# Routing a pair of tiles in 20 slots, with the first page table cut into four parts

### What does this kernel compute?

```python
def step(h, u_t):
    h = jnp.tanh(h @ A.T + u_t)
    return (h, h)

xn = layernorm(x, ln_w, ln_b)
u = xn @ Ws.T + bs + xn @ Wi.T + bi
_, H = jax.lax.scan(step, h0, u)                   # 256 steps in sequence
gate = sigmoid(xn @ Wg.T + bg)
x1 = layernorm(x + (H @ Wo.T + bo) * gate + x)     # no weights

scores = softmax(x1 @ gate_w.T)                    # 8 experts
_, idx = top_k(scores + gate_b, 2)
w = scores at idx
y = sum over the two experts e of w_e * ((silu((x1 @ w1[e] + b1[e]) * (x1 @ w3[e] + b3[e]))) @ w2[e] + b2[e])
z = the same form with the shared weights sw1, sw3, sw2
out = layernorm(x1 + y + z)
```

### Which lines change?

Routing of a pair takes slots 46 to 66 after the start of its second tile, where it took 46 to 78; tile 9 (and its pair) has an entry of its own that ends one slot earlier. Tiles 11, 13 and 15 keep their slots. Scattering of a pair starts with its row weights, at the rates of before. `table` becomes four functions: for the first phase they stand 67, 72, 75 and 78 slots after tile 9 begins (slots 211, 216, 219 and 222; all of it was in slot 222), for the second all in one slot as before. The reciprocal root of the middle normalization has one step of first order and then one of higher order, together with the guess 8 instructions in 3 slots, where there were 10 in 4. The row weights use instructions over both choices at once, 4 where there were 8.

```diff
@@ -1,6 +1,7 @@
 import concourse.bass as bass
 from concourse import mybir
 from contextlib import ExitStack
+from functools import partial
 
 
 def rnn_gate_moe_block(nc, x, Ws, bs, Wi, bi, Wo, bo, Wg, bg, ln_w, ln_b, A,
@@ -43,24 +44,27 @@
 
 
     AT = dict(load=-56, in_stats=-44, in_rstd=-42, in_scale=-34, in_norm=-23, xnT=-18, xnT_out=-16, gate=-14, gate_out=-12, u=-4,
-              ho=16, og=19, ogT=21, x1=23, mid_stats=25, mid_root0=26, mid_root1=27, mid_root2=28, mid_root3=29,
+              ho=16, og=19, ogT=21, x1=23, mid_stats=25, mid_root0=26, mid_root1=27, mid_root2=28,
               mid_norm0=31, mid_norm1=33, second=34, x1T=36, x1T_out=38, logits=42, logits_out=43, shared=39)
 
 
     AT_OWN = {
         0: dict(AT, xnT=-19, xnT_out=-17, u=-10, gate=0, gate_out=2),
         1: dict(AT, in_norm=-17, xnT=-12, xnT_out=-11, u=-9, gate=-7, gate_out=-6),
-        14: dict(AT, x1=23, mid_stats=24, mid_root0=25, mid_root1=25, mid_root2=26, mid_root3=26, mid_norm0=27, mid_norm1=28,
+        14: dict(AT, x1=23, mid_stats=24, mid_root0=25, mid_root1=25, mid_root2=26, mid_norm0=27, mid_norm1=28,
                  second=29, x1T=29, x1T_out=30, logits=33, logits_out=33),
-        15: dict(AT, og=18, ogT=19, x1=20, mid_stats=20, mid_root0=21, mid_root1=21, mid_root2=22, mid_root3=22, mid_norm0=23,
+        15: dict(AT, og=18, ogT=19, x1=20, mid_stats=20, mid_root0=21, mid_root1=21, mid_root2=22, mid_norm0=23,
                  mid_norm1=24, second=24, x1T=25, x1T_out=26, logits=28, logits_out=28)}
 
     GROUPS = [(0, 1), (2, 3), (4, 5), (6, 7), (8, 9), (10, 11), (12, 13), (14, 15)]
-    ROUTE = dict(top=46, tanh=49, exp=51, score=54, best=56, take=60, choose=64, rank=73, place=75, weigh=77, count=77, table=78, scatter=77)
+    ROUTE = dict(top=46, tanh=48, exp=49, score=51, best=53, take=55, choose=57, rank=61, place=63, weigh=66, count=65, table=67, sums=72, passed=75, pages=78, scatter=66)
     ROUTE_LATE = {
-        11: dict(top=46, tanh=48, exp=50, score=52, best=54, take=56, choose=59, rank=65, place=67, weigh=70, count=70, table=71, scatter=71),
-        13: dict(top=44, tanh=45, exp=46, score=46, best=47, take=47, choose=48, rank=49, place=50, weigh=50, count=50, table=50, scatter=52),
-        15: dict(top=28, tanh=28, exp=29, score=29, best=30, take=30, choose=31, rank=32, place=32, weigh=33, count=33, table=33, scatter=34)}
+        9: dict(top=46, tanh=47, exp=48, score=50, best=52, take=54, choose=56, rank=61, place=63, weigh=65, count=65, table=67, sums=72, passed=75, pages=78, scatter=65),
+        11: dict(top=46, tanh=48, exp=50, score=52, best=54, take=56, choose=59, rank=65, place=67, weigh=70, count=70, table=71, sums=71, passed=71, pages=71, scatter=71),
+        13: dict(top=44, tanh=45, exp=46, score=46, best=47, take=47, choose=48, rank=49, place=50, weigh=50, count=50, table=50, sums=50, passed=50, pages=50, scatter=52),
+        15: dict(top=28, tanh=28, exp=29, score=29, best=30, take=30, choose=31, rank=32, place=32, weigh=33, count=33, table=33, sums=33, passed=33, pages=33, scatter=34)}
+
+    RATE = {9: 1, 11: 2, 13: 2, 15: 2}
 
     PAD_AT, PAGES_FROM = 276, 250
     LOOK = 4
@@ -213,7 +217,7 @@
         found = []
         for b, tiles in enumerate(GROUPS):
             first = routed("scatter", b)
-            rate = 2 if tiles[-1] in ROUTE_LATE else 1 if closes(b) else 0.5
+            rate = RATE.get(tiles[-1], 0.5)
             if n >= first:
                 found += [(b, i) for i in range(2 * Q * len(tiles)) if n == first + int(i / rate)]
         return found
@@ -390,7 +394,7 @@
         def scattered(b):
             return 16 * 2 * Q * len(GROUPS[b])
 
-        TABLE, ROOT = 14, 10
+        TABLE, ROOT, THIRD = 14, 8, 0.375 ** 0.5
         b_of_phase = [group_of(k) for k in PHASES]
         IDLE = {-19: 12, -10: 4}
         GUESS = float(0x5f3759df)
@@ -779,19 +783,32 @@
             def mid_root(k, part):
 
                 y, ve_ = rstd["mid"][k % 2][:, :], ve["mid"][k % 2][:, :]
+
+                def then(step):
+                    v.wait_ge(root_step, ROOT * k + step)
                 if part == 0:
                     v.wait_ge(ve_ready["mid"], k + 1)
                     wait(v, normed["mid"], k - 1)
                     nc.vector.tensor_scalar(out=y.bitcast(int32), in0=ve_.bitcast(int32), scalar1=-0.5, scalar2=GUESS,
                                             op0=ALU.mult, op1=ALU.add).then_inc(root_step, 1)
+                elif part == 1:
+                    then(1)
+                    nc.vector.scalar_tensor_tensor(out=root_a[:, :], in0=y, scalar=-0.5, in1=y, op0=ALU.mult, op1=ALU.mult).then_inc(root_step, 1)
+                    then(2)
+                    tt(out=root_b[:, :], in0=root_a[:, :], in1=ve_, op=ALU.mult).then_inc(root_step, 1)
+                    then(3)
+                    nc.vector.scalar_tensor_tensor(out=y, in0=root_b[:, :], scalar=1.5, in1=y, op0=ALU.add, op1=ALU.mult).then_inc(root_step, 1)
                 else:
-                    done = ROOT * k + 3 * part - 2
-                    v.wait_ge(root_step, done)
-                    nc.vector.scalar_tensor_tensor(out=root_a[:, :], in0=y, scalar=-0.5, in1=y, op0=ALU.mult, op1=ALU.mult).then_inc(root_step, 1)
-                    v.wait_ge(root_step, done + 1)
+
+                    then(4)
+                    nc.vector.scalar_tensor_tensor(out=root_a[:, :], in0=y, scalar=THIRD, in1=y, op0=ALU.mult, op1=ALU.mult).then_inc(root_step, 1)
+                    then(5)
                     tt(out=root_b[:, :], in0=root_a[:, :], in1=ve_, op=ALU.mult).then_inc(root_step, 1)
-                    v.wait_ge(root_step, done + 2)
-                    nc.vector.scalar_tensor_tensor(out=y, in0=root_b[:, :], scalar=1.5, in1=y, op0=ALU.add, op1=ALU.mult).then_inc(root_step, 1)
+                    then(6)
+                    nc.vector.scalar_tensor_tensor(out=root_a[:, :], in0=root_b[:, :], scalar=-1.25 / THIRD, in1=root_b[:, :],
+                                                   op0=ALU.add, op1=ALU.mult).then_inc(root_step, 1)
+                    then(7)
+                    nc.vector.scalar_tensor_tensor(out=y, in0=root_a[:, :], scalar=1.875, in1=y, op0=ALU.add, op1=ALU.mult).then_inc(root_step, 1)
 
             def columns(b):
                 return Q * len(GROUPS[b])
@@ -889,26 +906,27 @@
 
             def route_weigh(b):
                 j = columns(b)
-                for c in range(2):
-                    ins = tt(out=hot[:, c, 0:j, :], in0=srow[:, 0:j, :], in1=across(place[:, c, 0:j]), op=ALU.is_equal)
-                ins.then_inc(route_step, 1)
+
+                def twice(t):
+                    return t.unsqueeze(1).to_broadcast([P, 2, j, E])
+                tt(out=hot[:, :, 0:j, :], in0=twice(srow[:, 0:j, :]), in1=place[:, :, 0:j].unsqueeze(3).to_broadcast([P, 2, j, E]),
+                   op=ALU.is_equal).then_inc(route_step, 1)
                 chained(b, 21)
-                for c in range(2):
-                    ins = tt(out=won[:, c, 0:j, :], in0=hot[:, c, 0:j, :], in1=ex8["wt"][:, 0:j, :], op=ALU.mult)
-                ins.then_inc(route_step, 1)
+                tt(out=won[:, :, 0:j, :], in0=hot[:, :, 0:j, :], in1=twice(ex8["wt"][:, 0:j, :]), op=ALU.mult).then_inc(route_step, 1)
                 chained(b, 22)
-                for c in range(2):
-                    for t, k in enumerate(GROUPS[b]):
-                        r = (k % NE) * 2 * Q + c * Q
-                        ins = nc.vector.tensor_reduce(out=x1[:, r:r + Q, GAIN], in_=won[:, c, t * Q:(t + 1) * Q, :], op=ALU.add, axis=AX.X)
+                for t, k in enumerate(GROUPS[b]):
+                    r = (k % NE) * 2 * Q
+                    ins = nc.vector.tensor_reduce(out=x1[:, r:r + 2 * Q, GAIN].rearrange("p (c q) -> p c q", c=2),
+                                                  in_=won[:, :, t * Q:(t + 1) * Q, :], op=ALU.add, axis=AX.X)
                 ins.then_inc(gain_ready, 1)
 
-            def table(c):
-
-
-                def then(step):
-                    v.wait_ge(table_step, TABLE * c + step)
-                n = PAGES[c]
+
+
+            def tabled(c, step):
+                v.wait_ge(table_step, TABLE * c + step)
+
+            def table_rows(c):
+                then = partial(tabled, c)
                 v.wait_ge(count_ps, c + 1)
                 nc.vector.tensor_copy(count[:, :], ranker(b_of_phase[c])[0:1, J * E:J * E + E]).then_inc(table_step, 1)
                 then(1)
@@ -923,6 +941,9 @@
                 then(3 + c)
                 nc.vector.tensor_scalar(out=rounded[:, :], in0=whole[:, :], scalar1=-ROUNDER, scalar2=float(PAGE),
                                         op0=ALU.add, op1=ALU.mult).then_inc(table_step, 1)
+
+            def table_sums(c):
+                then = partial(tabled, c)
                 then(4 + c)
                 if c == 1:
                     tt(out=left[:, :], in0=rounded[:, :], in1=done[:, 0:E], op=ALU.subtract).then_inc(table_step, 1)
@@ -934,6 +955,10 @@
```

(17 more changed lines are left out.)

### What does the profiler show before the change?

How to read it: one execution, slowest core, us unless ns; L and a number is a source line. 1 busy time by engine, 2 the same in 40 slices (tenths; PEclk the granted TensorE clock), 3 DMA queues, 4 the chain that set the end, 5 groups by cost and what they waited for, 6 DMA issues and landing times.

```text
span 545.1 us, 11285 instructions
## 1 busy us (share of the span) xinstructions
PE 490.3 (90%) x2878; PEld 392.2 (72%) x2878; DVE 341.0 (63%) x1567; ACT 337.4 (62%) x870; POOL 302.8 (56%) x337
## 2 busy tenths in 40 slices
PE   5889999999999997987799877999999999998991
PEld 3657777777777775876679756988888888885440
DVE  5353578878797969556575763455454544545882
ACT  3654777777776775335467544677777777772664
POOL 3000000575757565657477777777766677772442
PEclk9986999999999998569999888999999999999997
DMA  3761112132323222178545467456766677606792
GB/s 105 162 233 54 48 35 66 58 116 72 105 76 101 65 79 65 45 198 230 156 138 167 143 195 225 132 161 214 226 202 180 203 216 232 193 30 227 272 333 98
DMA packets 58229, 79.83 MB, mean 146 GB/s; under 512 B 11182, under 2 KB 37803, under 8 KB 58166
## 3 DMA queue, kind: packets, MB, share of 16 engines
q1 hardware_dynamic: 48940, 61.64, 38.5%
q0 software_dynamic: 8640, 16.93, 9.0%
q10 hardware_dynamic: 586, 0.53, 0.3%
HBM read 47.85 MB, written 25.84 MB: 135 GB/s over the span
## 4 chain that ended last, share of the span: by engine, by line
PE 63%; DVE 13%; issue 8%; ACT 6%; DMA 4%; POOL 2%; SPq 2%; ACTq 1%; DVEq 0%; POOLq 0%
PE pu L1233 13%; PE py L1178 7%; PE p L1161 6%; PE py L1179 6%; PE p L1166 6%; PE ph L1171 6%; DMA weights<-ys 3%; PE pm L1292 3%; DVE z L978 2%; PE pt L1315 2%; DVE z L973 2%; ACT t3a L612 2%; PE pu L1120 2%; PE pm L1249 2%; ACT hT L633 2%
## 5 line engine op out<-in xcount | busy, mean ns | idle before, releaser
L554 POOL DMA_INDIRECT ys<-yp,xp x142 | 139.9, 985 | 57.5 <-issue 37.8
L547 POOL DMA_INDIRECT xs<-x,place_i x128 | 124.3, 971 | 70.8 <-DVE x L903 35.8
L633 ACT ACTIVATE hT<-pu,bu 16x32 f32<-16x32 f32 x256 | 78.7, 307 | 84.1 <-PE pu L1233 81.1
L1233 PEld LDWEIGHTS pu<-hT,aT 128*128 128x128 f32 x512 | 85.4, 205 | 57.7 <-ACT hT L633 51.0
L1233 PE MATMUL pu<-hT,aT 128*128 128x32 f32 x512 | 105.8, 294 | 11.7 <-ACT hT L633 11.6
L624 ACT ACTIVATE hid<-z 128x512 f32<-128x512 f32 x103 | 64.7, 628 | 65.7 <-DVE z L978 64.4
L973 DVE SCALAR_TENSOR_TENSOR z<-p,wp,t3a 128x256 f32<-128x256 f32 x71 | 34.3, 483 | 84.3 <-ACT t3a L612 80.5
L1178 PE MATMUL py<-wp,hid 128*128 128x128 f32 x284 | 59.8, 293 | 9.6 <-DVE yp L999 7.4
L1178 PEld LDWEIGHTS py<-wp,hid 128*128 128x128 f32 x284 | 45.6, 195 | 24.5 <-DVE yp L999 12.6
L535 POOL TENSOR_TENSOR rstd_in<-ve_in,neghalf 128x4 f32<-128x4 f32 x16 | 16.4, 1024 | 79.1 <-DVE ve_in L769 78.8
L1179 PE MATMUL py<-wp,hid 128*128 128x128 f32 x284 | 56.0, 279 | 0.0
(11 more groups left out here) (247 smaller groups left out, 1011.5 us busy)
## 6 DMA issues: line engine op xcount, KB each, us to landing
wp<-packed SPq DMA_DIRECT2D x71, 320.0 KB, 3.3
xp<-xs SPq DMA_DIRECT2D x71, 130.0 KB, 2.6
weights<-ys SPq DMA_DIRECT2D x16, 512.0 KB, 5.2
xt<-in_L_attn_x SPq DMA_DIRECT2D x16, 256.0 KB, 3.1
x<-x SPq DMA_DIRECT2D x16, 256.0 KB, 2.7
packed<-weights SPq DMA_DIRECT2D x1, 2560.0 KB, 8.5
ys<-yp,xp POOLq DMA_INDIRECT x142
yb<-x SPq DMA_DIRECT2D x16, 128.0 KB, 2.7
```

The source lines that it names most:

```text
L547: g.indirect_dma_start(out=xs[:, :], out_offset=bass.IndirectOffsetOnAxis(ap=place_i[b % NB][:, c, t * Q + q:t * Q + q + 1], axis=0), in_= ...
L554: g.indirect_dma_start(out=ys[:, :], out_offset=bass.IndirectOffsetOnAxis(ap=xp[j % NX][:, h, DEST:DEST + 1].bitcast(int32), axis=0), in_= ...
L633: nc.scalar.activation(hT[k % 2][0:N, c], pu[k % 2][0:N, c], ACT.Tanh, bias=bu[:, 0:1]).then_inc(h_ready, 1)
L1233: nc.tensor.matmul(pu[k % 2][:, step_cols(t)], aT[:, :], before, start=False, stop=True, skip_group_check=True).then_inc(h_ps, 1)
```

### What were the times without the change?

| | |
|---|---|
| time, median of 3 runs | 546.09 us (542.32 to 549.29) |
| the profiled execution's own time | 546.87 us |
| its span in the profile | 545.1 us |
| TensorE busy (matmul) | 490.3 us, 90% |
| VectorE busy | 341.0 us, 63%, 1567 instructions |
| ScalarE busy | 337.4 us, 62% |
| GpSimd busy | 302.8 us, 56% |
| chain that ended last, by engine | PE 63%, DVE 13%, issue 8%, ACT 6%, DMA 4% |
| mean granted TensorE clock | 0.94 of full speed |

### Did it help?

Run time went down by 1.1%.

The changed kernel takes 539.73 us (median of 10 runs, 536.33 to 546.80) beside 546.23 us for the kernel before: ratio 0.9889, 95% interval 0.9845 to 0.9934, so 1.1% faster where 2.2% was forecast. The profiled execution took 539.17 us, its span is 537.4 us.

What follows compares the result with a forecast made beforehand. The prediction took the recurrence to bound the kernel around the first table, held up once by VectorE's pile. Sum: 546 - 12 (stall and low clock) + 1 (small waits) - 1 (later low clock) = 534 us, range 527 to 544 us.

Steps and rivals of the forecast that it cites:

- What bounds the kernel there: Around the first table: the recurrence, stalled once when VectorE's pile delays the gate product and ScalarE's silu waits 2.31 us.
- Which part of the change pays: Around the first table: four-part table, routing 12 slots earlier and two instructions fewer per root together remove the stall.
- The price of the stall, 12 us: From 210.78 to 241.38 us, 22 steps: stall and low clock behind it cost 12.0 us, all expected back.
- such a fall, with 543 us: When the pages begin: the clock falls anyway, leaving only the 3 us stall as gain; no chance of its own.
- The small waits of packed routing, 1 us: Other pairs' routing, packed from 31 slots into 20: VectorE nearly full, may lag three slots, adding 1 us.
- the way to a slower kernel: Earlier pairs: packed routing stalls two of them, each with 12 us of low clock, 558 us; over 2% slower 0.05.
- The low clock behind 241 us, 1 us back: Behind 241 us, after the stretch of the stall: a little low clock may go too, gaining 1 us.

### Why the direction was right and the size was not

**The main cause of the measured gain.** The kernel became 1.1% faster chiefly because the routing of tiles 8 and 9 left the slots around the first page table. Before, VectorE did the last root, the row weights and the table one behind the other, the gate product behind them came late, ScalarE's silu waited 2.31 us for it, and the recurrence stood still; from there TensorE was granted half its clock (1.2 instead of 2.4 GHz) for 27 us. From step 224 to 250 the recurrence took 33.89 us before and 23.84 us after. That the pile on VectorE makes the stall and the low clock is shown from both sides. Adding 3.94 us of useless VectorE work back into the one slot of the changed kernel made the silu wait 1.97 us, the stretch 34.03 us and the kernel 545.96 us, 5.1 us more than the kernel with the table in one piece that ran beside it. Moving nothing but that one pair's routing 12 slots earlier in the old kernel cut the wait to 0.24 us, the stretch to 25.71 us and the time by 0.6% (0.2 to 1.0%; by the medians 0.2%). How much of the 1.1% it makes is less certain: with the useless work the kernel was still 0.4% (0.1 to 0.8%) faster than before, with a stretch as long as before, and no run shows why.

**What bounds the kernel there** (forecast: the recurrence, held up once by VectorE's pile, because every later tanh stands behind the waiting silu): right, and half of the mechanism. TensorE itself also waited, as long as the silu, for another result of VectorE behind the same pile. In the kernel before:

```profile
213.85 1.12 PE L1120 MATMUL pt<-ident,x 128*128 128x128 f32 x4 [2.29 <-DVE x L1050]
```

**Which part of the change pays** (forecast: the table cut into four, the routing before it 12 slots earlier, and fewer instructions in each root, not weighed against each other): it is the routing slots. With the table put back as one piece and everything else kept, the kernel still gained 1.0% (ratio 0.9902), the silu waiting 0.41 us. The cheaper root and row weights put alone into the old kernel gave 1.0014, and taking them out of the changed one left it at 0.9842 (4 executions). Taking some 2 us of routing away was enough to keep the clock up behind the table, though not every wait: with the table in one piece TensorE still waited 1.19 us for the gated output `og` of VectorE two steps behind the silu.

**The price of the stall, 12 us** (forecast: the stall goes and the clock stays up, so all of it comes back): this is the step that failed. Over steps 227 to 249 the time beyond 0.844 us a step fell from 12.0 to 2.0 us: the stall went, but the clock fell anyway, at 221 us, 13 steps later than before. The forecast had named such a fall, with 543 us, as a possibility, for the time when the pages begin. In each of four kernels without the stall (the changed one, the one with the table in one piece, the old one with the one pair early, and the changed one with the old root and row weights) the clock fell at step 239 to 242, between 220.9 and 226.0 us. So the place goes with the schedule more than with the time. The stretch from step 224 to 250 then took 23.84, 26.89, 25.71 and 25.12 us, with 6.8 to 12.1 us of low clock in it: the gain there is 7.0 to 10.0 us. The two smaller gains, 7.0 and 8.2, are those of the kernels with the table in one piece, which keep 1.5 to 1.7 us of longer steps behind the table; with the table cut it is 8.8 and 10.0.

TensorE in the changed kernel around that fall, timeline, idle time and releaser in brackets (each pair of `pu<-hT,aT` products is one step of the recurrence):

```profile
218.28 0.41 PE L1263 MATMUL pu<-hT,aT 128*128 128x32 f32 x2
219.09 0.42 PE L1263 MATMUL pu<-hT,aT 128*128 128x32 f32 x2 [0.40 <-ACT hT L637]
219.91 0.42 PE L1263 MATMUL pu<-hT,aT 128*128 128x32 f32 x2 [0.40 <-ACT hT L637]
220.15 0.68 PE L1298 MATMUL pu<-hT,woT 128*128 128x256 f32 x2
220.74 0.41 PE L1263 MATMUL pu<-hT,aT 128*128 128x32 f32 x2
220.99 1.03 PE L1301 MATMUL pu<-hT,woT 128*128 128x256 f32 x2
...
222.24 0.61 PE L1263 MATMUL pu<-hT,aT 128*128 128x32 f32 x2
```

Two steps in a row TensorE idles 0.40 us, since no further tile is left whose rows would be transposed in slot 238, and from the instruction of 220.99 us on everything takes longer (1.03 us for the second half of a product whose first half took 0.68). Windows of the kernel before show no such fall between 55 and 205 us, where TensorE is busy 24.2 to 24.6 us of every 25 and idles once a tile, never in two steps running:

```profile
194.33 0.42 PE L1233 MATMUL pu<-hT,aT 128*128 128x32 f32 x2 [0.40 <-ACT hT L633]
...
207.83 0.41 PE L1233 MATMUL pu<-hT,aT 128*128 128x32 f32 x2 [0.40 <-ACT hT L633]
```

The pair of idle moments stands in slots 238 and 239 of all four kernels without the stall, and again in slots 248 and 249; wherever the clock was up at such a pair, it fell at most 2.6 us after the second. The Trainium skill, "TensorE: Matmul & The Clock Gate", section "A second HAM failure mode: psum-queue depth-cycling", tells of a kernel whose short idle moments between groups of matmuls made the gate go back and forth between its two levels. The trace agrees: 0.50 and 1.00 alternate between 221 and 239 us without a long idle stretch. That the idle steps cause the fall is argued from this order in time and not shown, and idle time alone doesn't decide it: in the old kernel with the one pair early TensorE idled 0.40 and 0.96 us in two steps running at 181 to 182 us, and with the table in one piece 0.54 and 1.19 us at 210 to 213 us, and the clock stayed up behind both. The one try to fill these slots, with extra multiplications, brought a wait of 0.61 us of its own, and the clock fell earlier still. So the cause of the fall stays open.

**The small waits of packed routing, 1 us** (forecast): 0.5 us. Steps 56 to 224 took 141.34 us before and 141.81 us after; every kernel with the packed slots shows 141.77 to 141.82, the two with the old slots 141.34 and 141.38. TensorE shows no new wait in that stretch, so the way to a slower kernel (packed routing that stalls two earlier pairs, 558 us) didn't open, with or without the cheaper instructions.

**The low clock behind 241 us, 1 us back** (forecast): not seen. In the profiled pair the stretch from step 250 to the 49th silu was 2.5 us longer (122.32 for 119.80), with 27.3 us of low clock in it for 17.1. But among all traces it runs from 118.2 to 123.3 us and doesn't follow the stall: 119.9 us with it (cheaper instructions alone) and 119.9 us without (table whole). So no effect of the change is shown there. What is on record of whole executions, 2 x (1 - mean granted clock) x span, says that low clock does come back elsewhere: 64 us in the mean of 38 executions of the kernel before, 52 us in 12 of the changed one. That is 11 us less, where the stretch from step 224 to 250 alone lost 20.5 us of it in the profiled pair. Whether the later stretches gather more of it because the kernel changed stays open.

**The sum as it came out.** The forecast was -12 (stall and low clock) +1 (packed routing) -1 (low clock behind). In the profiled pair the spans differ by 7.7 us: -10.0 us (step 224 to 250), +0.5 us (packed slots), +2.5 us (250 to the 49th silu), and -1.8, -0.2 and +1.3 us for the start, the pages and the end. The medians differ by 6.5 us, the interval is 3.6 to 8.5 us. Of the terms only the first is shown as the change's by further runs, and the second goes with the packed slots in every trace; the others are not told apart from what executions differ by.

### What carries over to other kernels?

When a stall is followed by a stretch of low TensorE clock, the stall's price is not the whole excess of that stretch: ask in which later slots the clock would fall without it, and take that part off. Look for the last few microseconds that tip an in-order engine over its slack: here moving 2 us of small work out of the slots kept the clock, and the large piece in the middle could stay. Look at every engine that stands behind the pile, not only at the one with the longest wait. Before crediting a stretch behind the change with a gain or a loss, compare it over several executions, and compare the low clock of whole executions too. A filler is a test of thin slots only if it goes into slots that are thin and waits for nothing.

### What did the runs show of the hardware?

- TensorE kept its full clock in a window of 5 us in which it was busy 3.27 us and idled 0.54 and 1.19 us (table whole, 210 to 215 us). It was at half clock right behind idle times of 1.64, 1.96 and 2.29 us (silu waits of 1.66, 1.97 and 2.31 us). Later it fell behind two idle moments of 0.40 us in consecutive steps.
- After these three stalls the clock stayed at 0.50 for 34, 38 and 27 us on end, though TensorE was busy 4.2 us or more of every 5 in nearly all of it. After the later fall it came back after 7 us in the changed kernel, after 10 us with the table in one piece, and after 17 us in the one with the old instructions.
- At half clock (steps 230 to 240 of the kernel before) a bare step of the recurrence takes 1.03 us where it takes 0.82 at full clock, and one with another product beside it 1.28 us for 0.82.
